# State inputs all by token, and three sets of PSUM banks for the expert quads after the last scan

**Trace summary.** The page is one execution under the profiler, slowest core; times in us unless marked ns, Lnnn a source line. Parts: engine busy times, 40 slices in busy tenths (PEclk is TensorE's granted clock), DMA queues, the critical chain, the costliest instruction groups (busy, mean ns, idle before and its releaser), DMA issues. The chain is left out here.

```text
span 1566.6 us, 25506 instructions
## 1 busy us (share of the span) xinstructions
PE 1215.4 (78%) x7749; PEld 976.5 (62%) x7749; DVE 1263.1 (81%) x2396; ACT 950.4 (61%) x1380; POOL 1006.0 (64%) x1254
## 2 busy tenths in 40 slices
PE   6779796889787878878697878879687878676673
PEld 3456565667666766666576667667566667566563
DVE  0799999797989989898989889898989889862221
ACT  2676674686677675867677675866677676521211
POOL 2676767774788658784778558784788658730431
PEclk9889897999999999999999998999999999887887
DMA  4210101243414542344314441344314441443663
GB/s 146 55 49 28 41 28 48 73 135 104 138 37 136 155 135 66 95 132 143 107 44 153 130 137 60 99 132 131 118 36 142 142 143 48 141 146 104 201 192 94
DMA packets 129594, 166.26 MB, mean 106 GB/s; under 512 B 12337, under 2 KB 83889, under 8 KB 129329
## 3 DMA queue, kind: packets, MB, share of 16 engines
q1 hardware_dynamic: 121264, 147.82, 30.3%
q0 software_dynamic: 8192, 16.79, 3.6%
HBM read 135.93 MB, written 28.64 MB: 105 GB/s over the span
## 5 line engine op out<-in xcount | busy, mean ns | idle before, releaser
L1111 DVE TENSOR_TENSOR_SCAN h<-dA,p_db 128x512 f32<-128x512 f32 x512 | 594.0, 1201 | 60.2 <-ACT p_db L830 48.7
L1130 DVE SCALAR_TENSOR_TENSOR yT<-p_hT,bcT,yT 128x256 f32<-128x256 f32 x960 | 394.7, 472 | 33.8 <-PE p_hT L910 31.2
L661 POOL TENSOR_TENSOR dBs<-w_sb,brow 128x1024 f32<-128x1024 f32 x128 | 302.7, 2364 | 162.3 <-ACT dA L777 144.0
L910 PE MATMUL p_hT<-ident,h 128*128 128x128 f32 x2048 | 297.6, 289 | 64.3 <-DVE yT L1130 59.6
L777 ACT ACTIVATE dA<-dt_sb,A_sb 128x510 f32<-128x510 f32 x512 | 334.4, 710 | 1.0
L910 PEld LDWEIGHTS p_hT<-ident,h 128*128 128x128 f32 x2048 | 250.3, 150 | 102.9 <-issue 74.8
L668 POOL TENSOR_SCALAR dBT<-wT,bcT 128x256 f32<-128x256 f32 x512 | 250.6, 489 | 53.4 <-ACT wT L809 13.2
L830 ACT ACTIVATE p_db<-dBs,eps 128x512 f32<-128x512 f32 x256 | 172.3, 686 | 158.2 <-DVE h L1111 130.5
L896 PE MATMUL p_db<-ident,dBT 128*128 128x128 f32 x1024 | 159.2, 298 | 52.8 <-DVE h L1111 33.5
L702 POOL DMA_INDIRECT xs_dram<-xn,slot x128 | 127.0, 992 | 108.9 <-DVE expert_of L1231 74.2
L716 POOL DMA_INDIRECT ysel<-ys_dram,slot x128 | 123.0, 961 | 100.2 <-issue 50.3
(11 more groups left out here) (120 smaller groups left out, 1498.7 us busy)
## 6 DMA issues: line engine op xcount, KB each, us to landing
wring<-w_moe_dram SPq DMA_DIRECT2D x191, 384.0 KB
brow<-bc_rows_dram SPq DMA_DIRECT2D x128, 256.0 KB
xt<-xs_dram SPq DMA_DIRECT2D x41, 256.0 KB
ys_dram<-yo SPq DMA_DIRECT2D x41, 256.0 KB
x_sb<-x_dram SPq DMA_DIRECT2D x16, 256.0 KB, 4.7
out_dram<-x SPq DMA_DIRECT2D x16, 256.0 KB, 3.8
xs_dram<-ysel SPq DMA_DIRECT2D x4, 512.0 KB, 5.5
xs_dram<-xn,slot POOLq DMA_INDIRECT x128
```

The lines of the kernel that those rows point to most:

```text
L661: pool.tensor_tensor(dBs[:, at % DBS_RING], w_sb[:], brow[:, at % BROW_RING].rearrange("p (o t) -> p o t", o=1).broadcast_to([P, HALVES, T ...
L910: mm = pe.transpose(p_hT[pair][:, c, half * P:(half + 1) * P], h[:, j % 2, half, t0:t0 + P], ident[:])
L1111: dve.tensor_tensor_scan(h[:, j % 2, half], dA[:, j % DA_RING, half], p_db[half][:], 0.0, ALU.mult, ALU.add).then_inc(scan_done, 1)
L1130: op = dve.scalar_tensor_tensor(yT[:, g % 2, cc], p_hT[pair][:, c], scalar, yT[:, g % 2, cc], ALU.mult, ALU.add)
```

**Old kernel.**

- timed, median of 3 (lowest, highest): 1550.38 us (1547.03, 1553.28)
- the profiled execution, its own time: 1568.39 us
- its span: 1566.6 us
- VectorE, TensorE, GpSimd, ScalarE busy: 1263.1, 1215.4, 1006.0, 950.4 us
- start of the first and of the last scan: 50.5 and 1390.7 us
- mean granted TensorE clock: 0.919
- DMA: 166.26 MB, 106 GB/s on average

**Task.**

```python
x = x + mixer(layernorm(x))
x = x + experts(layernorm(x))

def mixer(x):                       # 256 inner channels, 16 states
    xc, z = split(x @ in_proj_w.T)
    u  = causal_conv4(xc) + conv_b
    dt = clip(sigmoid(u @ dt_w.T + dt_b), 1e-4, 1)
    Bm, Cm = u @ B_w.T, u @ C_w.T
    for t in range(256):
        state = exp(clip(dt[t] * A, -5, 5)) * state + dt[t] * Bm[t] * u[t] + 1e-6
        y[t] = sum(state * Cm[t], -1) + D * u[t]
    return (y * silu(z)) @ out_w.T

def experts(x):                     # 8 experts, 256 hidden features, 1 shared network
    shared = silu(x @ sg_w.T) * (x @ su_w.T) @ sd_w.T
    p, idx = top_k(sigmoid(x @ router_w.T + bias), 2)
    routed = sum_j p_j / sum(p) * (silu(x @ wg[idx_j].T) * (x @ wu[idx_j].T)) @ wd[idx_j].T
    return shared + routed
```

**Patch.** All units get their input by token. For 11 of the 16 states GpSimd scales `wT` (kind "p"), for 5 ScalarE does (kind "s"), with a bias for the constant; TensorE transposes all of them into `p_db`. The rows of B, their DRAM buffer, their DMA transfers, GpSimd's multiplication and ScalarE's copy are gone. The scans and the sums of the two halves are placed one by one in the tables, and the 29 operations of the routing too, each with its wait in front of it instead of behind it. All order tables are new. After the last scan, quads take three sets of banks in turn (`p_gu`, `p_db`, `p_hT`), their products lie in `hm` or in `wT`, and quads start one table slot apart; expert weights have 8 places instead of 7, and 8 more in `dA` once the scans are over. The last two groups are batches of their own, as they were.

```diff
-KINDS = "dadadadadadadada"
+KINDS = "pspsspspppppppsp"
-DBT_RING = 2
+DBT_RING = 3
-CLAMP_LEAD = 1
+CLAMP_LEAD = 3
-W_RING = 7
+W_RING = 8
-ROUTE_RING = 3
+ROUTE_RING = 5
...
-FAST_SLOTS = 12
-FAST_FROM = NS * GROUPS - FAST_SLOTS
-FAST_QUAD = 2
+TAIL = NS * GROUPS + 1
+TAIL_QUAD = 1
+TAIL_WEIGHT = 2
+END_SLOTS = 14
+END_FROM = NS * GROUPS - END_SLOTS
+END_QUAD = 2
...
-        cursor += FAST_QUAD if cursor >= FAST_FROM else QUAD_SLOTS
+        cursor += TAIL_QUAD if cursor >= TAIL else END_QUAD if cursor >= END_FROM else QUAD_SLOTS
...
+def bank_sets():
+
+    sets, before, last = [], [], {}
+    for at, (slot, _) in enumerate(ORDER):
+        chosen = 0 if slot < TAIL else (sets[-1] + 1) % 3
+        sets.append(chosen)
+        before.append(last.get(chosen))
+        last[chosen] = at
+    return sets, before
...
+        spare = dA[:].rearrange("p n h t -> p (n h t)").rearrange("p (n f) -> p n f", f=WROW)
+
+        def weights_of(at):
+
+            if at < TAIL_TILE:
+                return wring[:, at % W_RING], w_loaded[at % W_RING], 16 * (at // W_RING + 1)
+            turn, place = divmod(at - TAIL_TILE, W_RING + SPARE)
+            if place >= W_RING:
+                return spare[:, place - W_RING], spare_loaded[place - W_RING], 16 * (turn + 1)
+            place = (TAIL_TILE + place) % W_RING
+            return wring[:, place], w_loaded[place], 16 * (len(range(place, TAIL_TILE, W_RING)) + turn + 1)
+
+        gu_banks = [p_gu, [p_db[i][:].rearrange("p (f t) -> p f t", f=2) for i in range(2)], p_hT]
+        hm_of = [hm[:]] + [wT[:, j].rearrange("p (i f) t -> p i f t", f=2) for j in range(2)]
...
-                if kind == "d":
-                    if n == KINDS.index("d"):
-                        pool.wait_ge(w_ready, 2 * (g + 1))
-                    pool.wait_ge(brow_loaded[at % BROW_RING], 16 * (at // BROW_RING + 1))
-                    at_least(pool, db_by_act, 2 * (at - DBS_RING) + 2)
-                    pool.tensor_tensor(dBs[:, at % DBS_RING], w_sb[:], brow[:, at % BROW_RING].rearrange(
-                        "p (o t) -> p o t", o=1).broadcast_to([P, HALVES, TOK]), ALU.mult).then_inc(dbs_ready, 1)
...
-            def input_by_channel(j, half):
-                if not 0 <= j < UNITS or KINDS[j % NS] != "d":
+            def state_input(j):
+                if not 0 <= j < UNITS:
                     return
-                at = of_kind("d", j)
-                act.wait_ge(dbs_ready, at + 1)
-                at_least(act, scan_done, 2 * (j - 1) + half + 1)
-                act.activation(p_db[half][:], dBs[:, at % DBS_RING, half], ACT.Identity,
-                               bias=eps[:]).then_inc(db_by_act, 1)
+
+                g, n = divmod(j, NS)
+                if KINDS[n] != "s":
+                    return
...
+                at_least(act, db_by_pe, 2 * (j - DBT_RING) + 2)
+                for c in range(CHUNKS):
+                    op = act.activation(dBT[:, j % DBT_RING, c], wT[:, g % 2, c], ACT.Identity,
+                                        scale=bcT[:, g % 2, c, n:n + 1], bias=eps[:])
+                op.then_inc(dbt_by_act, 1)
...
-                at_least(pe, prod_done, 2 * (at - 1) + i + 1)
+                banks = gu_banks[BANK_SET[at]]
+                if BEFORE[at] is not None:
+                    pe.wait_ge(prod_done, 2 * BEFORE[at] + i + 1)
+                elif BANK_SET[at] == 1:
+                    pe.wait_ge(scan_done, HALVES * UNITS)
+                elif BANK_SET[at] == 2:
+                    pe.wait_ge(mac_done, PAIRS * UNITS)
...
-                if name == "br":
-                    pe.wait_ge(misc_emptied, misc_at["u1", g])
-                    for q in range(HALVES):
-                        mm = pe.matmul(p_misc[0:NS, :], wbc_sb[:, q, 0:NS], u_sb[:, g % 3, q],
-                                       start=q == 0, stop=q == HALVES - 1)
```

More of the change, by code:

```diff
@@ L34 @@
 DT_MIN = 1e-4
-BATCHES = tuple((g, g + 1) for g in range(0, GROUPS - 2, 2)) + ((GROUPS - 2,), (GROUPS - 1,))
+ALONE = 2
+BATCHES = tuple((g, g + 1) for g in range(0, GROUPS - ALONE, 2)) + tuple((g,) for g in range(GROUPS - ALONE, GROUPS))
 MOST = max(len(gs) for gs in BATCHES) * CHUNKS
@@ L141 @@
 EVAC_LAG = 4
-FAST_LAGS = (0, 0, 1, 1, 2, 2)
+TAIL_LAGS = (0, 0, 1, 1, 2, 2)
 WEIGHT_LEAD = 2
 XT_LEAD = 2
-LOAD_LEAD = 4
-GATHER_LAG = 2
+LOAD_LEAD = 5
+GATHER_LAG = 4
 def scatter_from(b):
@@ L196, in plan @@
     for slot, quad in ORDER:
-        fast = slot >= FAST_FROM
+        fast = slot >= END_FROM
         for i in range(2):
[L199 to L204, removed]
+            put("gate", slot + (TAIL_LAGS[0] if fast else GATE_LAGS[i]), quad, i)
+            put("up", slot + (TAIL_LAGS[2] if fast else UP_LAGS[i]), quad, i)
+            put("prod", slot + (TAIL_LAGS[3] if fast else PROD_LAGS[i]), quad, i)
+            put("down", slot + (TAIL_LAGS[4] if fast else DOWN_LAGS[i]), quad, i)
+        put("silu", slot + (TAIL_LAGS[1] if fast else SILU_LAG), quad)
+        evac = slot + (TAIL_LAGS[5] if fast else EVAC_LAG)
         if quad[0] == "shared":
@@ L287 @@
 XT0 = tuple(sum(-(-r // 4) for r in ROUTED[:b]) for b in range(len(BATCHES)))
+TAIL_TILE = ROUTED0[-2]
+SPARE = 8
 def quad_of_routed(at):
@@ L448, in build @@
         w_ready = sem("w_ready")
[L449 to L452, removed]
+        dbt_by_pool = sem("dbt_by_pool")
+        dbt_by_act = sem("dbt_by_act")
         db_by_pe = sem("db_by_pe")
-        db_by_act = sem("db_by_act")
         exp_done = sem("exp_done")
@@ L470, in build @@
         w_loaded = [sem(f"w_loaded{j}") for j in range(W_RING)]
+        spare_loaded = [sem(f"spare_loaded{j}") for j in range(SPARE)]
         gate_in_psum = sem("gate_in_psum")
@@ L569, in _ @@
                         load_x(k)
-                    if name == "bs" and group_of(k, 1) is not None:
-                        store_rows(k + 1)
-                    if name == "br":
-                        load_row(u + ROW_LEAD)
                     if name == "T":
@@ L841, in silu @@
                 at = QUAD[quad]
-                at_least(act, down_in_psum, at)
+                into, banks = hm_of[BANK_SET[at]], gu_banks[BANK_SET[at]]
+                if BEFORE[at] is not None:
+                    act.wait_ge(down_in_psum, BEFORE[at] + 1)
+                elif BANK_SET[at]:
+                    act.wait_ge(scan_done, HALVES * UNITS)
                 for i in range(2):
@@ L845, in silu @@
                     act.wait_ge(gate_in_psum, 2 * at + i + 1)
-                    act.activation(hm[:, i, :, 0:n], p_gu[i][:, :, 0:n], ACT.Silu).then_inc(silu_done, 1)
+                    act.activation(into[:, i, :, 0:n], banks[i][:, :, 0:n], ACT.Silu).then_inc(silu_done, 1)
             def empty_down(b, q):
@@ L888, in inputs_by_channel @@
             def inputs_by_channel(j, half):
-                if not 0 <= j < UNITS or KINDS[j % NS] != "a":
+                if not 0 <= j < UNITS:
                     return
-                at = of_kind("a", j)
-                pe.wait_ge(dbt_ready, at + 1)
+                kind = KINDS[j % NS]
+                pe.wait_ge(dbt_by_pool if kind == "p" else dbt_by_act, of_kind(kind, j) + 1)
                 at_least(pe, scan_done, 2 * (j - 1) + half + 1)
@@ L896, in inputs_by_channel @@
                     mm = pe.transpose(p_db[half][:, c * P:(c + 1) * P],
-                                      dBT[:, at % DBT_RING, c, half * P:(half + 1) * P], ident[:])
+                                      dBT[:, j % DBT_RING, c, half * P:(half + 1) * P], ident[:])
                 mm.then_inc(db_by_pe, 1)
@@ L1028, in gate @@
                     for t in range(2 * i, min(2 * i + 2, tiles_of_quad(quad))):
-                        tile = ROUTED0[b] + 4 * r + t
-                        pe.wait_ge(w_loaded[tile % W_RING], 16 * (tile // W_RING + 1))
-                at_least(pe, prod_done, 2 * (at - 1) + i + 1)
+                        _, loaded, value = weights_of(ROUTED0[b] + 4 * r + t)
+                        pe.wait_ge(loaded, value)
+                banks = gu_banks[BANK_SET[at]]
+                if BEFORE[at] is not None:
+                    pe.wait_ge(prod_done, 2 * BEFORE[at] + i + 1)
[3 more added lines that the diff above has]
+                    pe.wait_ge(mac_done, PAIRS * UNITS)
                 for w, tokens, cols in tiles(quad, i):
                     for half in range(2):
-                        mm = pe.matmul(p_gu[i][:, half, cols], w[:, half * P:(half + 1) * P], tokens,
+                        mm = pe.matmul(banks[i][:, half, cols], w[:, half * P:(half + 1) * P], tokens,
                                        start=True, stop=True)
@@ L1039, in up @@
                 pe.wait_ge(silu_done, 2 * QUAD[quad] + i + 1)
+                banks = gu_banks[BANK_SET[QUAD[quad]]]
                 for w, tokens, cols in tiles(quad, i):
                     for half in range(2):
-                        mm = pe.matmul(p_gu[i][:, half, cols], w[:, HID + half * P:HID + (half + 1) * P], tokens,
```

(152 more changed lines are left out.)

185 lines of the change are left out of this document (53 added, 132 removed), and 51 rows, old and new, of tables (ACT_FIRST, ACT_SLOTS, DVE_LAST, DVE_SLOTS).

**Effect.** Run time went down by 7.0%.

The changed kernel takes 1442.43 us (median of 4, 1441.13 to 1444.89), the kernel before in the same comparison 1551.83 us (1547.03 to 1553.51): ratio 0.9302, 95% interval 0.9276 to 0.9327, or 109.4 us less.

The account below looks back on a forecast made before the run. VectorE was taken to set the time while scans run, TensorE second. From 1550 us, 52 came off the scan stage and 45 off what follows the last scan, giving about 1455 us, range 1395 to 1530.

Parts of the forecast that it names:

- 52 us less for the scan stage: Scan stage: of the 1342 us from first to last scan, 1290 were expected to remain.
- 45 us less behind it: After the last scan: of the 176 us there, 45 us counted as saved by letting neighbouring quads overlap.
- The scans' waits for ScalarE's copy go: Scan stage: token inputs remove these waits from the path, 16.2 of 27.5 us idle in the stretch profiled.
- VectorE operations that slow down beside GpSimd's long multiplication get shorter: Scan stage: they may get shorter with that multiplication gone; the combine took 473 ns; no separate saving given.
- TensorE rises to over 90%: Scan stage: TensorE goes from about 80% to over 90% busy, so VectorE's idle tenth was not expected to vanish.
- The strongest other way: Scan stage: scans wait for TensorE's fixed order; full 159 us added gives about 1665, half 1585; slower by over 0.5%: 0.10.
- Three sets and more weight places give 45 us: After the last scan: they let neighbouring quads overlap, saving 45 us; the rest is the last group's own chain.
- the quads' turn at one pair of banks: After the last scan: a quad's gate, up and product wait in turn; TensorE busy 24.35 of 40 us.

**Why the prediction was right in time and wrong about the scan stage.**

**The cause.** The kernel takes 1442.43 us in place of 1551.83 (ratio 0.9302). About 74 us of the 123 between the two traces lie in the stage of the scans and about 50 us behind the last scan. In the scan stage the new inputs by themselves gain nothing: put alone into the old order they took 19 us off VectorE's busy time and added 79 us to its idle time, and the kernel took 1607.95 us against 1554.07. The gain comes with the new order of the operations, which takes off another 30 us of VectorE's busy time and 104 us of its idle time. VectorE's own table is needed for it: with that table of before put back alone, 102 of the 109 us were gone (1544.36 us), VectorE was idle 82 us longer in the stage, and TensorE waited 79.6 us for the product of the quads in place of 1.1. What fits the changed kernel's own trace is that VectorE now makes what TensorE needs before TensorE stands in front of it: TensorE's waits for VectorE's sums and products fell from 59.6 and 25.1 us to 9.7 and 1.1. Behind the last scan, taking away the extra weight places cost 29 us (1471.68 us), with a quad's tokens loaded ahead of its weights, and going back to one set of banks, with quads two slots apart, cost 12 us (1454.13 us).

**The time.** 1455 us was forecast, 52 us less for the scan stage and 45 us less behind it; the traces show 73.5 and 49.5 us less. That the sum came within 13 us is in part luck. The prediction put the first part down to the change of inputs, which alone made the kernel 54 us slower, and it gave no price to the new order, without which the gain is not there.

**"The scans' waits for ScalarE's copy go": the step that failed.** The prediction counted these 16 us of idle time as removed from the path. They went, but not to zero: without the one long wait at the start, 16 us for ScalarE's copy became 52 us for TensorE's transposes. The idle time that went is that of the state sums (30.0 to 0.4 us) and of the router's logits (24.1 to 0.5 us), which the prediction did not name. Both are waits for TensorE, so the order of TensorE's operations bears on both.

**"VectorE operations that slow down beside GpSimd's long multiplication get shorter": right, and small.** The combine went from a mean of 473 to 346 ns over the scan stage. (It adds an expert's result to a token; `begins` and `key` are small operations of the routing.) Three groups of VectorE's operations give the most: the combine (96 x 473 ns before), 8 `begins` (from 1786 ns to 307) and 8 `key` (from 1086 ns to 358); with equal numbers 12 + 12 + 6 = 30 us, of the 48.6 us by which its busy time fell. Another gain was not named in the prediction: with the 29 routing operations grouped again instead of spread between others, the changed kernel took 17 us more, and VectorE was busy 8 us more.

**"TensorE rises to over 90%": right in size.** TensorE was forecast to pay 159 us for the added transposes and paid 139.3 (the mean fell from 298 to 281 ns with the granted clock of the stage up from 0.94 to 0.97). It is busy 1132.40 of 1268 us, 89%, just under the forecast.

**The strongest other way was the true outcome of half the change.** The prediction gave 1585 us if half the added transposes landed on the path. With the new inputs alone in the old order the kernel took 1607.95 us, for a reason close to the one given: not the transposes' length, but that they are now every scan's only source and stand behind whatever TensorE waits for. With the transposes of the next group's norm moved behind the inputs of the next slot, 44.6 us came back. In the new order the same move the other way cost nothing (1438.3 us), because there the norm was no longer late: TensorE waited 2.8 us for it in place of 56.9. GpSimd's old table alone cost nothing either (1439.36 us): with it GpSimd waits ahead of the norm again, but the norm's transposes stand behind the inputs.

**"Three sets and more weight places give 45 us": right in sum, wrong in weight.** The prediction named the quads' turn at one pair of banks as the limit, and the weight places only beside it. Taken away one at a time, the places cost 29 us and the sets with their closer quads 12; they were not taken away together, so the two need not add up to the 49.5 us. Without the places, TensorE waited 23 us for weights behind the last scan, with the three sets there. A third part was not in the forecast: fewer expert tiles are left for that stretch, 588 matmuls in place of 677, and TensorE busy 23 us less, in part since its granted clock there was 0.84 in place of 0.79. What the fewer tiles gave in time was not measured.

**What stays open.** The tables of TensorE and ScalarE were not put back by themselves, and the new order was not tried with the inputs by channel. GpSimd's old table and the old place of the norm's transposes, which cover for each other, were not put back together. So it is shown that VectorE's order is needed for the gain, not that it would bring it alone. GpSimd's new table in the old order of the others was 60 us slower than that order with its own (1623.39 against 1563.35 us), with 27 us of new waits for clamps whose lead stayed as in the old order: part of such a cost can be that two tables do not fit each other. So the 102 us may overstate what VectorE's new table is worth in itself. That late products hold up the scans in that run is argued from the order and the sums of the waits, and only about a third of the scans' waits follow a late product closely.

**What to carry to other kernels.**

When a change makes one in-order engine the only supplier of the engine that sets the time, look at what stands in front of the supply in its order, and who is late for it; the added operations' own time (139 us here) was not what decided. Undo the order tables apart from the operations, one engine at a time, before crediting a gain to the operations; and where one change can cover for another, undo the two together as well, as was not done here. When quads or tiles are to overlap, count the places for what they load before the banks that they compute in.

**What the runs showed of the hardware.**

A VectorE operation of 8 elements per partition can take as long as a GpSimd multiplication of 1024. The minimum, median and maximum of one `begins` of the routing, which reads two tiles of SBUF, in the kernel before and in the changed one:

```profile
L1205 DVE TENSOR_TENSOR begins<-ends,tiles_of x9: 166/2286/2294, 239.4 to 1444.4; 128x8 f32<-128x8 f32 x9
```

```profile
L1231 DVE TENSOR_TENSOR begins<-ends,tiles_of x9: 166/324/382, 242.4 to 1357.1; 128x8 f32<-128x8 f32 x9
```

Six of the nine took 2.29 us before, and each of the six started 0.08 us after a GpSimd multiplication of 2.35 us and ended with it. One of them:

```profile
404.49 2.35 POOL L661 TENSOR_TENSOR dBs<-w_sb,brow 128x1024 f32<-128x1024 f32 x1 [0.56 <-ACT dA L777]
```

```profile
404.57 2.29 DVE L1205 TENSOR_TENSOR begins<-ends,tiles_of 128x8 f32<-128x8 f32 x1
```

In the changed kernel the six of 0.32 to 0.38 us ran beside GpSimd's scalings of 479 ns. The combine, with a median of 346 ns in both kernels, had a maximum of 2433 ns before and of 356 ns after. With the multiplication gone and the old order kept, `begins` took 166 ns on average. The Trainium skill, "SBUF — State Buffer", section "Who interferes with whom", says that a VectorE instruction with two SBUF inputs contends with a GpSimd instruction that reads SBUF, and that the loser blocks fully rather than sharing. These rows agree: the six that started just after the multiplication lasted until it ended, and in the changed kernel, where no combine ran beside a multiplication or a scaling of GpSimd, each had its usual length. The scan, which takes one of its inputs from PSUM, had 1201 and 1204 ns in the two kernels.
